# Decay matrices of a Mamba-2 mixer: segment sums of four heads from one matmul instead of eight

## The chip, the cores and the metric

The kernel runs on one core of a Trainium2 chip. Its engines are TensorE (PE in the profile), VectorE (DVE), ScalarE (ACT), GpSimd (POOL) and the DMA queue engine SyncE (SP). The metric is the device time of one execution in microseconds, the median of several.

## The reference: a Mamba-2 mixer and a mixture of experts

Input is 4 sequences of 512 tokens, 256 wide. A layer norm and the mixer come first, then a second layer norm and a routed feed-forward block with two shared experts and the best two of eight. The change touches only the mixer's decay matrices. The reference writes them so (8 heads):

```python
dA = jnp.transpose(dtc * A, (0, 3, 1, 2))
A_cum = jnp.cumsum(dA, -1)
Lmat = jnp.exp(_segsum(dA))      # exp(cs[l] - cs[s]) for s <= l, else 0
Y_diag = jnp.einsum('bclhn,bcshn,bhcls,bcshp->bclhp', Cc, Bc, Lmat, xd)
```

The reference cuts a sequence into chunks of 32 tokens; the kernel cuts it into 4 chunks of 128, which gives the same sums. For each chunk and each of 8 heads it needs a 128x128 matrix exp(cs[l] - cs[s]) with everything above the diagonal zero, 4 x 4 x 8 = 128 matrices in all. cs is the running sum of dA within the chunk.

## The kernel before

All orders are written out by hand: each engine has its own instruction stream, and semaphores (`wait_ge`, `then_inc`) tie them together. An engine takes its stream strictly in order, so an instruction that waits holds up all that stands behind it.

The mixer runs a batch (one sequence) as 4 chunks c = 0 to 3. `mixer(b, more)` on each engine holds one pass per chunk. While batch b is scanned, the front of batch b + 1 (norm, input projection, convolution, step sizes dt) is worked into the same passes: turns and norm at c = 0, `front_dt` and three features at c = 1, three features and two z tiles at c = 2, two z tiles at c = 3. Parts of the previous chunks also follow: `turn_gated` and `gated_high` one chunk behind, `project` two behind, `turn_second` and `router_logits` three behind. The last batch has no next front, and three drain passes follow it. Then come the shared experts and 39 routed tiles, which the change leaves alone.

The decay matrices of the next chunk are made in two halves of four heads, all in one PSUM bank, SEG:

- TensorE, `segments` (L1336): a matmul of the identity with `later` (0 on and below the diagonal, a huge negative number above it) fills the bank, 512 columns (L1341). Then each head adds its cs[l] on all partitions: the column of dA, broadcast 128 times as weights, against a triangle of ones. dA is split into `dah`, rounded to fp32r, and the remainder `dal`, and both are added: eight matmuls of 128 columns (L1345).
- ScalarE, `decays` (L570): four exponentials of 128x128, one a head, whose bias subtracts cs[s] (`ncs`) (L577).
- VectorE, `scores` (L894): `mt` = the eight matrices times C·B, 128x1024 (L898). TensorE's `scan` (L1397) uses it (L1403).

In a pass TensorE's order is: `from_state`, `skipped` (L1394), `turn_gated`, first half of `segments`, `project`, `new_state`, `scan`, second half of `segments`, `turn_x` and `products` of the next chunk, `turn_second`, then front work and `router_logits`.

At c = 3 the next batch's first chunk is prepared. TensorE's `front_sums` (L1329) forms the running sums and totals once dt is known (L1334 is its last matmul). ScalarE copies them (L559), VectorE negates and subtracts (L882, L884), ScalarE loads the exp table, does the exponentials, then loads the SiLU table and runs `front_silu`, the convolution's activation `xc` (L554), for which `turn_x(b + 1, 0)` (L1361) waits. VectorE's third pair of convolution taps (`front_taps`, L839) stands in this pass too, and GpSimd's `rstd_gated` (L422), `rstd_second`, `gated` (L417) and `decayed_x` (L402).

In the prologue VectorE builds three fp32r constants ahead of `front_norm(0)` (L822), then splits the input weights (L1010). Lines 1282 to 1284 are a helper, `three`, which writes a product as three fp32r matmuls (high x high, high x low, low x high).

## Time and profile before

| what | value |
|---|---|
| median of 3 runs (lowest, highest) | 769.7 us (768.44, 771.58) |
| profiled execution, span | 770.9 us |
| mean granted TensorE clock | 0.953 of full speed |
| TensorE matmuls, busy | 664.8 us, 86% |
| VectorE busy | 557.5 us, 72% |
| ScalarE busy | 448.7 us, 58% |
| GpSimd busy | 377.9 us, 49% |

The mixer takes about the first 285 us, the feed-forward part the rest. A row of the timeline has a start and a length, and in brackets how long the engine sat idle before it and what ended that. Matmuls overlap, so the time that one takes up on TensorE is the distance from its start to the next start, not its length. In the chain of waits a piece has the time that it added to the chain. The clock is a share of full speed: 1.00 is 2.4 GHz, 0.50 is 1.2 GHz.

### The profile page before, as it was taken

The page shows a single profiled execution, that of the slowest core. Times are in us where ns is not written, and L with a number is a line of the kernel's source. Part 1 is how long each engine was busy: PE and PEld are TensorE (multiplying, and loading weights), DVE is VectorE, ACT ScalarE, POOL GpSimd, SP SyncE. Part 2 cuts the span into 40 slices and gives each one's busy share as a digit, 9 for nine tenths or more (in the row PEclk, how much of TensorE's full clock was granted, in tenths as well). Part 3 has the DMA queues.
Part 4 walks back from the last instruction along what each step waited for, and adds up shares of the span by engine and source line. Part 5 has one row for each costly group of instructions (what it writes and reads, how often), then busy time and mean ns, then how long its engine had stood idle before and what let it go on. Part 6 is the DMA issues. An engine that isn't in the chain of part 4 may idle for free.

```text
span 770.9 us, 14934 instructions
## 1 busy us (share of the span) xinstructions
PE 664.8 (86%) x4295; PEld 594.5 (77%) x4295; DVE 557.5 (72%) x897; ACT 448.7 (58%) x909; POOL 377.9 (49%) x321
## 2 busy tenths in 40 slices
PE   3979989989988869999999987899888988898830
PEld 3668878878877758788888876888888888888830
DVE  5757767767766647775333347999999999999926
ACT  3755764673584343243232236888888888888812
POOL 1023244145225310044447725878777777778724
PEclk9989989999999959999999999999999999999965
DMA  9700000000000028012247005111111101110036
GB/s 320 256 0 1 8 16 8 8 8 14 7 7 14 8 69 375 1 55 82 82 172 231 0 16 219 41 41 34 34 41 41 35 33 41 41 41 33 28 113 234
DMA packets 30677, 54.14 MB, mean 70 GB/s; under 512 B 4525, under 2 KB 26836, under 8 KB 29236
## 3 DMA queue, kind: packets, MB, share of 16 engines
q1 hardware_dynamic: 25924, 40.49, 15.2%
q0 software_dynamic: 4432, 9.33, 3.5%
q10 hardware_dynamic: 288, 3.93, 1.3%
q8 instruction: 15, 0.25, 0.1%
q14 instruction: 18, 0.15, 0.1%
HBM read 35.08 MB, written 18.65 MB: 70 GB/s over the span
## 4 chain that ended last, share of the span: by engine, by line
PE 56%; DVE 16%; issue 12%; ACT 6%; DVEq 4%; DMA 3%; ACTq 1%; SPq 0%; POOL 0%
PE bank L1282 14%; PE bank L1284 12%; PE bank L1283 12%; DVE x2l L1209 5%; PE bank L1403 4%; PE bank L1345 3%; DVEq L1204 3%; DVE rhl L1219 2%; PE bank L1394 2%; PE bank L1378 2%; DMA wres<-experts_dram 1%; DVE res L1275 1%; PE bank L1386 1%; ACT xc L554 1%; PE bank L1341 1%
## 5 line engine op out<-in xcount | busy, mean ns | idle before, releaser
L1209 DVE TENSOR_TENSOR x2l<-wres,x2h 128x768 fp32r<-128x768 f32 x117 | 185.8, 1614 | 12.1 <-ACT x2h L749 11.4
L484 POOL TENSOR_TENSOR x2l<-wres,x2h 128x512 fp32r<-128x512 f32 (+1 forms) x78 | 153.3, 1966 | 70.9 <-ACT x2h L749 69.9
L749 ACT ACTIVATE x2h<-wres 128x768 fp32r (+2 forms) x195 | 155.7, 840 | 2.0 <-issue 1.3
L1282 PE MATMUL bank<-x2h,xsh 128*128 128x256 f32 (+1 forms) x312 | 103.0, 330 | 28.7 <-DVE xsl L1213 28.5
L1284 PE MATMUL bank<-x2h,xsl 128*128 128x256 f32 (+1 forms) x312 | 96.0, 308 | 0.0
L1283 PE MATMUL bank<-x2l,xsh 128*128 128x256 f32 (+1 forms) x312 | 95.7, 307 | 0.0
L1282 PEld LDWEIGHTS bank<-x2h,xsh 128*128 128x128 f32 x312 | 58.6, 188 | 38.2 <-issue 35.4
L472 POOL DMA_INDIRECT slot_x<-xg,slot_i x32 | 34.3, 1072 | 86.0 <-DVE slot_i L1146 47.3
L685 ACT ACTIVATE hh<-gate 128x512 fp32r<-128x512 f32 x40 | 25.3, 632 | 76.1 <-DVE gate L1042 72.4
L577 ACT ACTIVATE seg_e<-bank,sm 128x128 f32<-128x128 f32 x128 | 36.4, 368 | 50.5 <-PE bank L1345 50.4
L1282 PE MATMUL bank<-x2h,wh 128*128 (+1 forms) x160 | 63.8, 399 | 1.9 <-DVE wl L1163 1.7
L1283 PE MATMUL bank<-x2l,wh 128*128 (+1 forms) x160 | 63.5, 397 | 0.0
L489 POOL DMA_INDIRECT chosen_y<-ry,slot_rows x39 | 58.3, 1494 | 10.6 <-ACT ry L732 4.9
L1284 PE MATMUL bank<-x2h,wl 128*128 (+1 forms) x160 | 63.3, 396 | 0.0
L1282 PE MATMUL bank<-x2h,rhh 128*128 128x256 f32 x195 | 58.3, 299 | 2.4 <-DVE rhl L1219 2.2
L1042 DVE TENSOR_TENSOR gate<-gate,bank 128x512 f32<-128x512 f32 x40 | 27.4, 686 | 44.6 <-PE bank L1284 44.3
L1283 PEld LDWEIGHTS bank<-x2l,xsh 128*128 128x128 f32 x312 | 58.9, 189 | 0.0
L1284 PEld LDWEIGHTS bank<-x2h,xsl 128*128 128x128 f32 x312 | 58.7, 188 | 0.0
L839 DVE SCALAR_TENSOR_TENSOR acc<-xp,conv_s,acc 128x512 f32<-128x512 f32 x72 | 49.1, 746 | 9.6 <-ACT acc L534 9.6
L1284 PE MATMUL bank<-x2h,rhl 128*128 128x256 f32 x195 | 55.2, 283 | 0.0
L1283 PE MATMUL bank<-x2l,rhh 128*128 128x256 f32 x195 | 54.9, 281 | 0.0
L1044 DVE TENSOR_TENSOR hl<-gate,hh 128x512 fp32r<-128x512 f32 x40 | 27.7, 692 | 29.2 <-ACT hh L685 28.5
(237 smaller groups left out, 1864.2 us busy)
## 6 DMA issues: line engine op xcount, KB each, us to landing
wres<-experts_dram SPq DMA_DIRECT2D x8, 1920.0 KB, 13.1
slot_x<-zero SPq DMA_DIRECT2D x1, 4992.0 KB, 22.9
xg<-slot_x SPq DMA_DIRECT2D x38, 128.0 KB, 2.0
wres<-chosen_y SPq DMA_DIRECT2D x16, 256.0 KB, 5.3
wres<-experts_dram ACTq DMA_DIRECT2D x2, 1920.0 KB, 9.9
xn_d<-xn SPq DMA_DIRECT2D x16, 128.0 KB, 1.7
xg<-xn_d SPq DMA_DIRECT2D x8, 256.0 KB, 2.7
out_dram<-res SPq DMA_DIRECT2D x8, 256.0 KB, 3.6
```

What stands on the lines that cost most here:

```text
L472: pool.indirect_dma_start(slot_x, to_slot(k, t), xg[:, c, :], None).then_inc(xg_sent, 16)
L484: pool.tensor_tensor(piece(w_low, i), resident(e, i), piece(w_high, i).bitcast(F32), ALU.subtract).then_inc(w_low_ready[i], 1)
L489: pool.indirect_dma_start(chosen_y, bass.IndirectOffsetOnAxis(ap=slot_rows[:, n:n + 1], axis=0), ry[:], None).then_inc(ry_saved, 16)
L577: act.activation(seg_e[:, h, :], SEG[:, (h % 4) * P:(h % 4 + 1) * P], ACT.Exp, bias=ncs[:, c * HEADS + h:c * HEADS + h + 1]).then_inc(exp_ ...
L749: act.activation(piece(w_high, i), resident(e, i), ACT.Copy).then_inc(w_high_ready[i], 1)
L839: dve.scalar_tensor_tensor(acc[:, m, :], xp[:, m, w:w + SEQ], conv_w(m, w), acc[:, m, :], ALU.mult, ALU.add).then_inc(conv_step, 1)
L1044: dve.tensor_tensor(hl[:, i, :], gate[:, i % 2, :], hh[:, i, :].bitcast(F32), ALU.subtract).then_inc(hl_ready, 1)
L1209: dve.tensor_tensor(piece(w_low, i), resident(e, i), piece(w_high, i).bitcast(F32), ALU.subtract).then_inc(w_low_ready[i], 1)
L1282: pe.matmul(out, ah, bh, start=start, stop=False)
L1283: pe.matmul(out, ah, bl, start=False, stop=False)
L1284: return pe.matmul(out, al, bh, start=False, stop=stop)
L1403: last = pe.matmul(YB[:, h * HD:(h + 1) * HD], mt[:, h, :], xd[:, h * HD:(h + 1) * HD], start=False, stop=h == HEADS - 1)
```

## The change

For every batch, one fp32 matmul (`da4` against the triangle of ones, 128x128) now gives the running sums of all 32 chunk-and-head pairs as rows, four copies of them. A row group of 32 partitions stands for each copy: high part, low part, negated high part, negated low part. ScalarE takes the sums to SBUF twice (`cs_high` rounded to fp32r, and a signed copy), VectorE combines them into `cs_part` (`front_parts`). GpSimd then spreads them (`front_segments`): `seg_col` has, in its lower 64 partitions, the sums placed in the block of their head and zeros elsewhere; `seg_row` has, in its upper 64, the negated sums placed in their chunk. The other halves of both are constant selectors, built once in the prologue. One matmul of 128x512 with `seg_row` of the chunk as weights and four heads' columns of `seg_col` then yields cs[l] - cs[s] for four heads, on top of the mask matmul, and one exponential of 128x512 without a bias takes the place of four. `ncs`, `dah`, `dal` and `uptor` go. In the prologue VectorE writes a sign table with eight memsets, reduces a one-hot table (`cell`, from GpSimd) three times and makes two wide broadcast copies.

At c = 3, where the next batch's operands are being built, the segments of its first chunk move: the first half from ahead of `project` to behind `scan`, the second half to behind `turn_second`; on ScalarE `square` goes ahead of the first exponentials.

```diff
+            pool.memset(cell[:], 0.0).then_inc(cell_ready, 1)
+            pool.wait_ge(cell_ready, 1)
+            pool.affine_select(out=cell[:], in_=cell[:], compare_op=ALU.not_equal, fill=1.0, base=0,
+                               pattern=[[-HEADS, 4 * CH], [-1, HEADS]], channel_multiplier=1).then_inc(cell_ready, 1)
...
+            def front_segments(b):
+
+                pool.wait_ge(seg_step, 3 * b + 1)
+                pool.wait_ge(seg_ps, 2 * CH * b)
+                pool.wait_ge(diag_ready, 4)
+                lows, highs = slice(0, P // 2), slice(P // 2, P)
+                pool.tensor_tensor(seg_col[lows], of_head[lows].rearrange("p (h o) -> p h o", o=1).broadcast_to([P // 2, HEADS, P]),
+                                   cs_part[lows, 1, :].rearrange("p (o l) -> p o l", o=1).broadcast_to([P // 2, HEADS, P]), ALU.mult).then_inc(seg_step, 1)
+                pool.wait_ge(seg_step, 3 * b + 2)
+                pool.tensor_tensor(seg_row[highs], of_chunk[highs].rearrange("p (c o) -> p c o", o=1).broadcast_to([P // 2, CH, P]),
+                                   cs_part[highs, 1, :].rearrange("p (o l) -> p o l", o=1).broadcast_to([P // 2, CH, P]), ALU.mult).then_inc(seg_step, 1)
+                pool.wait_ge(seg_step, 3 * b + 3)
...
+                    if more and c == 3:
+                        front_segments(b + 1)
                     if one:
                         rstd_gated(*one)
...
+            def front_cs_high(b):
+                act.wait_ge(cs_ps, b + 1)
+                act.wait_ge(seg_step, 3 * b)
+                act.activation(cs_high[:], GBB[:, 320:320 + P], ACT.Copy).then_inc(csh_ready, 1)
+                act.activation(cs_part[:, 0, :], GBB[:, 320:320 + P], ACT.Copy, scale=sign[:, 0:1]).then_inc(csh_ready, 1)
...
             def decays(b, c, half):
                 n = b * CH + c
-                for h in range(4 * half, 4 * half + 4):
-                    if h % 4 == 0:
-                        act.wait_ge(seg_ps, 2 * n + half + 1)
-                        act.wait_ge(cs_step, 2 * b + 2)
-                        act.wait_ge(mt_ready, n)
-                    act.activation(seg_e[:, h, :], SEG[:, (h % 4) * P:(h % 4 + 1) * P], ACT.Exp,
-                                   bias=ncs[:, c * HEADS + h:c * HEADS + h + 1]).then_inc(exp_done, 1)
+                act.wait_ge(seg_ps, 2 * n + half + 1)
+                act.wait_ge(mt_ready, n)
+                act.activation(seg_e[:, 4 * half:4 * half + 4, :], SEG[:].rearrange("p (h l) -> p h l", h=4), ACT.Exp).then_inc(exp_done, 1)
...
                     if more and c == 3:
+                        front_cs_high(b + 1)
                         front_sums(b + 1)
                         gated_high(*one)
                         front_exps(b + 1)
+                        square(*one)
                         decays(*nxt, 0)
-                        square(*one)
...
-                dve.scalar_tensor_tensor(da, dt, -1.0, neg_a[:], ALU.mult, ALU.mult).then_inc(da_ready, 1)
-                dve.wait_ge(da_ready, 5 * b + 3)
-                dve.wait_ge(seg_ps, 2 * CH * b)
-                dve.tensor_copy(dah[:], da).then_inc(da_ready, 1)
-                dve.wait_ge(da_ready, 5 * b + 4)
-                dve.tensor_tensor(dal[:], da, dah[:].bitcast(F32), ALU.subtract).then_inc(da_ready, 1)
+                four = lambda ap: ap.rearrange("p (o n) -> p o n", o=1).broadcast_to([P, 4, CH * HEADS])
+                dve.scalar_tensor_tensor(da4[:].rearrange("p (o n) -> p o n", o=4), four(dt), -1.0, four(neg_a[:]), ALU.mult, ALU.mult).then_inc(da_ready, 1)
+
+            def front_parts(b):
+
+                dve.wait_ge(csh_ready, 2 * b + 2)
+                dve.wait_ge(seg_step, 3 * b)
+                dve.scalar_tensor_tensor(cs_part[:, 1, :], cs_high[:].bitcast(F32), sign[:, 1:2], cs_part[:, 0, :], ALU.mult, ALU.add).then_inc(seg_step, 1)
 
             def front_sums(b):
                 dve.wait_ge(cs_ready, b + 1)
-                dve.wait_ge(exp_done, CH * HEADS * b)
-                dve.tensor_scalar(ncs, cstot[:, 0:CH * HEADS], -1.0, None, ALU.mult).then_inc(cs_step, 1)
...
+            for q, (of_sum, of_high) in enumerate(((0.0, 1.0), (1.0, -1.0), (0.0, -1.0), (-1.0, 1.0))):
+                dve.memset(sign[q * 32:(q + 1) * 32, 0:1], of_sum).then_inc(table_ready, 1)
+                dve.memset(sign[q * 32:(q + 1) * 32, 1:2], of_high).then_inc(table_ready, 1)
...
+            dve.tensor_copy(seg_col[P // 2:P], of_head[P // 2:P].rearrange("p (h o) -> p h o", o=1).broadcast_to([P // 2, HEADS, P])).then_inc(diag_ready, 1)
+            dve.tensor_copy(seg_row[0:P // 2], of_chunk[0:P // 2].rearrange("p (c o) -> p c o", o=1).broadcast_to([P // 2, CH, P])).then_inc(diag_ready, 1)
             front_norm(0)
...
             def front_sums(b):
 
-                pe.wait_ge(da_ready, 5 * b + 5)
+                pe.wait_ge(da_ready, 3 * b + 3)
                 pe.wait_ge(gb_ready, CH * b)
-                pe.matmul(GBB[:, 256:256 + CH * HEADS], upto[:], da, start=True, stop=True)
...
+                pe.matmul(GBB[:, 320:320 + P], da4[:], upto[:],
+                          start=True, stop=True)
...
             def segments(b, c, half):
 
                 n = b * CH + c
-                pe.wait_ge(exp_done, HEADS * n + 4 * half)
-                pe.wait_ge(da_ready, 5 * b + 5)
+                pe.wait_ge(exp_done, 2 * n + half)
                 pe.matmul(SEG[:], identr[:], laterr[:].rearrange("p (o l) -> p o l", o=1).broadcast_to([P, 4, P]), start=True, stop=False)
-                for h in range(4):
-                    col = c * HEADS + half * 4 + h
-                    for part in (dah, dal):
-                        last = pe.matmul(SEG[:, h * P:(h + 1) * P], part[:, col:col + 1].broadcast_to([P, P]), uptor[:],
-                                         start=False, stop=h == 3 and part is dal)
-                last.then_inc(seg_ps, 1)
+                pe.wait_ge(seg_step, 3 * b + 3)
+                pe.matmul(SEG[:], seg_row[:, c, :], seg_col[:, 4 * half:4 * half + 4, :], start=False, stop=True).then_inc(seg_ps, 1)
...
-                    if nxt:
+                    if nxt and c < CH - 1:
                         segments(*nxt, 0)
...
                     if c < CH:
                         scan(b, c)
-                    if nxt:
+                    if nxt and c == CH - 1:
+                        segments(*nxt, 0)
+                    if nxt and c < CH - 1:
                         segments(*nxt, 1)
...
                     if more and c == 3:
+                        segments(b + 1, 0, 1)
                         front_z(b + 1, 2)
```

TensorE at c = 3 of the first batch, before, from the sums to the front work (bank is any PSUM bank; L1333, L1334 are `front_sums`, L1412 `turn_gated`, L1282 to L1284 with `wouth` `project`, L1403 `scan`, L1433 `turn_second`):

```order
L1334 MATMUL bank<-sm,ones 128x32
L1412 MATMUL bank<-ident,yg 128x128 x4
L1341 MATMUL bank<-laterr,identr 128x512
L1345 MATMUL bank<-uptor,dah 128x128
L1345 MATMUL bank<-uptor,dal 128x128
...
L1282 MATMUL bank<-wouth,ygh 128x256
...
L1403 MATMUL bank<-xd,mt 128x64 x8
L1341 MATMUL bank<-laterr,identr 128x512
L1345 MATMUL bank<-uptor,dah 128x128
...
L1433 MATMUL bank<-ident,xn 128x128 x2
L1282 MATMUL bank<-winh,xth 128x512
```

The same place now (L1377 to L1380 are `front_sums`, L1453 `turn_gated`, L1444 `scan`, L1386 and L1388 `segments`, L1474 `turn_second`):

```order
L1377 MATMUL bank<-upto,da 128x128
...
L1380 MATMUL bank<-da,ones 128x32
L1453 MATMUL bank<-ident,yg 128x128 x4
L1326 MATMUL bank<-wouth,ygh 128x256
...
L1444 MATMUL bank<-xd,mt 128x64 x8
L1386 MATMUL bank<-laterr,identr 128x512
L1388 MATMUL bank<-seg_col,seg_row 128x512
L1474 MATMUL bank<-ident,xn 128x128 x2
L1386 MATMUL bank<-laterr,identr 128x512
L1388 MATMUL bank<-seg_col,seg_row 128x512
L1326 MATMUL bank<-winh,xth 128x512
```

Both halves of the next chunk's segments now stand behind `scan`, with only `turn_second` between them, and ahead of the remaining z tiles.

GpSimd at c = 3 of the first batch, now (L415 and L418 are `front_segments`, L447 and L449 `rstd_gated`, L454 and L456 `rstd_second`, L442 `gated`):

```order
L415 TENSOR_TENSOR seg_col<-of_head,cs_part 64x1024
L418 TENSOR_TENSOR seg_row<-of_chunk,cs_part 64x512
L447 TENSOR_TENSOR var_y<-ms,eps 128x1
L449 TENSOR_TENSOR rstd_y<-var_y,power 128x1
L454 TENSOR_TENSOR var<-mv,eps 128x1
L456 TENSOR_TENSOR rstd<-var,power 128x1
L442 TENSOR_TENSOR yg<-y,zs 128x512
```

Before, the same place began with `rstd_gated`; the two spreading instructions now stand ahead of it.

ScalarE at the same place, now (`seg_e` is the exponential of a half, `sq` is `square`, `xc` the convolution's SiLU):

```order
L592 ACTIVATE cs_high<-bank 128x128
L593 ACTIVATE cs_part<-bank,sign 128x128
L587 ACTIVATE cstot<-bank 128x64
L626 ACTIVATE ygh<-bank 128x512
L599 ACT_TABLE_LOAD
L599 ACTIVATE ecstot<-cstot 128x64
...
L619 ACTIVATE sq,ms<-yg 128x512
L608 ACTIVATE seg_e<-bank 128x512
L633 ACTIVATE x2f<-bank 128x256
...
L608 ACTIVATE seg_e<-bank 128x512
...
L582 ACTIVATE xc<-acc 128x512 x6
```

Before, the row of `cstot` came first and the first four exponentials stood ahead of `sq`.

## Rows read from the trace of the kernel before

**Rows 1.** The page: busy time, share and count of each engine.
```profile
PE 664.8 (86%) x4295; PEld 594.5 (77%) x4295; DVE 557.5 (72%) x897; ACT 448.7 (58%) x909; POOL 377.9 (49%) x321
```
**Rows 2.** Windows: length, busy PE, PEld, DVE, ACT, POOL, clock, DMA; five chunks.
```profile
165.59:179.01 13.42, 12.41 (x83) 10.99 (x82) 10.57 (x22) 7.06 (x20) 6.35 (x10) 0.87 0.03 10
179.01:196.95 17.94, 17.77 (x111) 15.31 (x111) 11.02 (x19) 7.38 (x22) 7.72 (x8) 0.90 0.02 7
196.95:214.05 17.10, 17.10 (x106) 14.30 (x105) 14.37 (x26) 11.09 (x27) 3.79 (x5) 1.00 0.02 8
214.05:229.26 15.21, 12.58 (x90) 11.20 (x89) 9.57 (x22) 13.13 (x29) 4.56 (x5) 1.00 0.03 9
240.71:251.99 11.28, 10.15 (x77) 8.90 (x77) 7.46 (x12) 4.48 (x15) 5.96 (x8) 1.00 0.04 13
```
**Rows 3.** Groups by line, first 330 us: line, tiles, count | busy, mean ns | idle.
```profile
L577 ACT ACTIVATE seg_e<-bank,sm 128x128 f32<-128x128 f32 x128 | 36.4, 368 | 50.5 <-PE bank L1345 50.4
...
L532 ACT ACTIVATE xp<-bank 128x512 f32<-128x512 f32 x24 | 14.4, 599 | 17.8 <-PE bank L1284 17.2
```
**Rows 4.** Timeline of TensorE, third batch, second chunk: start, length, line, operands.
```profile
188.05 0.47 PE L1341 MATMUL bank<-laterr,identr 128*128 128x512 f32 x1
188.36 0.22 PE L1345 MATMUL bank<-uptor,dah 128*128 128x128 f32 x1
...
189.20 0.62 PE L1361 MATMUL bank<-ident,xc 128*128 128x128 f32 x4
...
192.23 0.39 PE L1283 MATMUL bank<-xtl,winh 128*128 128x512 f32 x1
192.46 0.40 PE L1284 MATMUL bank<-xth,winl 128*128 128x512 f32 x1
```
**Rows 5.** Timelines of VectorE and TensorE, third batch, first chunk.
```profile
173.95 0.69 DVE L923 COPY y<-bank 128x512 f32<-128x512 f32 x1 [0.58 <-PE bank L1403]
...
177.39 1.41 PE L1293 MATMUL bank<-ident,xn 128*128 128x128 f32 x7 [0.72 <-DVE xn L822]
```
**Rows 6.** Timelines of TensorE, VectorE, ScalarE at the end of the third batch.
```profile
215.94 0.39 PE L1334 MATMUL bank<-sm,ones 128*128 128x32 f32 x2
...
220.89 0.48 PE L1341 MATMUL bank<-laterr,identr 128*128 128x512 f32 x1
...
227.80 0.65 PE L1361 MATMUL bank<-ident,xc 128*128 128x128 f32 x4 [2.22 <-ACT xc L554]
...
220.72 4.06 DVE L839 SCALAR_TENSOR_TENSOR acc<-xp,conv_s,acc 128x512 f32<-128x512 f32 x6
...
224.19 1.28 ACT L554 ACT_TABLE_LOAD   x1
```
**Rows 7.** GpSimd: timeline of the third batch, and its routed-stage group by shape.
```profile
178.66 2.29 POOL L402 TENSOR_TENSOR xdd<-xd,sm 128x512 f32<-128x512 f32 x1 [1.47 <-DVE xd L892]
...
220.83 0.68 POOL L422 TENSOR_TENSOR var_y<-ms,eps 128x1 f32<-128x1 f32 x1 [14.21 <-ACT sq L589]
...
229.35 1.04 POOL L402 TENSOR_TENSOR xdd<-xd,sm 128x512 f32<-128x512 f32 x1 [2.19 <-DVE xd L892]
...
L484 POOL TENSOR_TENSOR x2l<-wres,x2h 128x1024 fp32r<-128x1024 f32 x39 | 101.5, 2603 | 69.7 <-ACT x2h L749 69.7
```
**Rows 8.** Timelines of VectorE and TensorE in the prologue and first chunk.
```profile
7.75 1.38 DVE L822 TENSOR_SCALAR xn<-res,mv,rstd 128x256 f32<-128x256 f32 x4 [1.16 <-issue]
10.52 2.84 DVE L1010 TENSOR_TENSOR winl<-w_in_s,winh 128x2576 fp32r<-128x2576 f32 x1 [1.38 <-ACT w_dt L517]
...
47.16 1.23 DVE L898 TENSOR_TENSOR mt<-seg_e,gb 128x1024 f32<-128x1024 f32 x1 [5.46 <-ACT seg_e L577]
...
45.75 2.02 PE L1394 MATMUL bank<-diag_d,xc 128*128 128x128 f32 x8
```
**Rows 9.** Chain of work that ended last: start, length, piece.
```profile
165.65 2.01 PE bank L1394 x8
...
229.43 0.89 PE bank L1394 x8
```

More of the change, by code:

```diff
@@ L86, in program @@
         laterr = mb("laterr", [P, P], F32R)
-        uptor = mb("uptor", [P, P], F32R)
         identr = mb("identr", [P, P], F32R)
+        cell = mb("cell", [P, 4 * CH, HEADS])
+        of_group = mb("of_group", [P, 4 * CH])
+        of_head = mb("of_head", [P, HEADS])
+        of_chunk = mb("of_chunk", [P, CH])
+        sign = mb("sign", [P, 2])
+        da4 = mb("da4", [P, 4 * CH * HEADS])
+        cs_high = mb("cs_high", [P, P], F32R)
+        cs_part = mb("cs_part", [P, 2, P])
+        seg_row = mb("seg_row", [P, CH, P], F32R)
+        seg_col = mb("seg_col", [P, HEADS, P], F32R)
         diag_d = mb("diag_d", [P, XT, P])
@@ L110, in program @@
         sm = mb("sm", [P, 16, CH * HEADS])
-        dtx, nab, te, u1, rem, ru, cor, lnu, sp, dt, da, ncs, dend, dte, dt_low = (sm[:, i, :] for i in range(15))
+        dtx, nab, te, u1, rem, ru, cor, lnu, sp, dt, dend, dte, dt_low = (sm[:, i, :] for i in range(13))
         cstot = mb("cstot", [P, 2 * CH * HEADS])
         ecstot = mb("ecstot", [P, 2 * CH * HEADS])
-        dah = mb("dah", [P, CH * HEADS], F32R)
-        dal = mb("dal", [P, CH * HEADS], F32R)
         seg_e = mb("seg_e", [P, HEADS, P])
@@ L237, in program @@
             sem(n) for n in ("y_ps", "y1_ready", "y2_ready", "yg_ready", "ms_ready", "vary_ready", "rstdy_ready", "ygt_ps", "ygh_ready", "ygl_ready", "attn_ps"))
+        cell_ready, table_ready, csh_ready, seg_step = (sem(n) for n in ("cell_ready", "table_ready", "csh_ready", "seg_step"))
         x1_ready, mv2_ready, rstd2_ready, xn2_ready, x2t_ps, x2f_ready, x2h_ready, x2l_ready, lg_ps, lg_ready = (
@@ L449, in _ @@
             front_rstd(0)
+            front_segments(0)
             decayed_x(0, 0)
@@ L666, in _ @@
             front_silu(0)
+            front_cs_high(0)
             front_sums(0)
@@ L968, in mixer @@
                     if more and c == 3:
+                        front_parts(b + 1)
                         front_sums(b + 1)
@@ L1027, in _ @@
             front_taps(0, 2)
+            front_parts(0)
             front_sums(0)
```

22 lines of the change are left out of this document (14 added, 8 removed).

## The prediction

> **What bounds the kernel now.** I read the page's busy shares first: TensorE is busy 86% of 770.9 us and every other engine 72% or less [rows 1]. The change lies in the mixer alone, so I read windows there, one per chunk [rows 2]. In the third batch TensorE is busy 17.77 of 17.94 us at c = 1 and all 17.10 us at c = 2: there every microsecond of its work sets the end. At c = 0 it is busy 12.41 of 13.42 and at c = 3 12.58 of 15.21: there something else ends a wait. In the drain batch a chunk takes 11.28 us, TensorE 10.15 of it. The groups by line give the price of the exponentials [rows 3], the timelines the distance between matmuls [rows 4] and what ends TensorE's waits: at c = 0 the norm of the next batch on VectorE, 0.72 us before the turns at 177.39 [rows 5]; at c = 3 the activation xc, 2.22 us before turn_x at 227.80 [rows 6].
>
> **What a half of segments costs.** Before, the mask matmul starts at 188.05 and what follows the eight head matmuls at 189.20: 1.15 us a half, 0.31 to the first head matmul at 188.36 and 0.84 for eight [rows 4]. The new half is the mask matmul (0.31) and one of 512 columns. Matmuls of that width in fp32r follow each other in 0.23 us (192.23 to 192.46) [rows 4], so 0.54 us. A half saves 0.61, a chunk 1.22; 32 halves would save 19.5. ScalarE's four exponentials at 0.37 each, overlapping to 1.14 a half, become one of 128x512, for which the copy out of PSUM of that size stands, 0.60 [rows 3]: about 0.5 off the latency of a half.
>
> **Where it counts, by chunk.**
> - c = 1 and c = 2, three batches each: TensorE has no gap, so 1.22 each, 6 x 1.22 = 7.3 us.
> - c = 0 of the second and third batch: the first half stands ahead of scan, for whose end VectorE waits 0.58 us before it copies y and begins the norm [rows 5]. The wait can shrink by 0.53 or so and the norm, then the turns, come earlier by that. The second half's saving falls into the wait for the norm. 2 x 0.53 = 1.1 us.
> - The last batch, c = 0 to 2: both halves are TensorE work in a chunk that it fills but for 1.13 us of 11.28 [rows 2]; in that gap router_logits waits for ScalarE, which does the second half's exponentials first. TensorE's own turns fill most of the time that these lose, so I give ScalarE 0.2 of its 0.5. 3 x (1.22 + 0.2) = 4.3 us.
> - c = 3, three times, is the new wait, below. First sum: 7.3 + 1.1 + 4.3 = 12.7 us.
>
> **The new chain at c = 3.** Before, the sums are ready at 215.94 + 0.39 = 216.3 [rows 6]. Now an fp32 matmul 128 wide comes ahead, two records of the eight that take 0.89 in the chain, so 0.22 [rows 9]: 216.55. ScalarE makes two copies of 128x128, at most 0.37 each by the exponentials of that size [rows 3]: 217.3. VectorE combines them, some 0.3: 217.6. GpSimd idles then (its rstd_gated comes at 220.83) and starts at 217.7. Its 512-wide product over broadcast operands took 1.04 with no one in the way and 2.29 beside VectorE [rows 7]; I count columns alone, so that half the partitions save nothing. So the 1024-wide one is bounded by 2.1 and 4.6, and I take the 2.60 mean of the routed stage's 1024-wide group [rows 7]; the 512-wide one by 1.04 and 2.29, and I take 1.7, one VectorE tap of waiting. The operands are ready at 217.7 + 2.6 + 0.1 + 1.7 = 222.1, with ends at 220.9 and 224.7.
> TensorE is there earlier: the second half started at 220.89 [rows 6]; with the first half's 1.15 gone from ahead of it and 0.22 added it is 220.0, with the mask 220.3. It waits 1.8 us. Queued behind that wait are turn_second, both z tiles, the logits and turn_x; the z tiles and turns wait for nothing else. Then: product 0.5, exponential 0.6, hand-overs 0.1: 223.3; second half 0.31 + 0.5, exponential 0.6: 224.8 for the SiLU table, which stood at 224.19 [rows 6]. xc and turn_x follow it, so a boundary costs 0.6 us (from -0.6 to +3.2 with the ends above): three, 1.8 us. The z tiles, 3.3 us with the logits, end about 227.4 and meet turn_x at 228.4, so they are covered; that cover goes first if the operands come later. The delayed rstd_gated and rstd_second end near 225.3, when VectorE's taps (220.72 to 224.78) are just done: no cost.
>
> **The port.** GpSimd's 512-wide product at 178.66 took 2.29 while VectorE ran the 1024-wide scores, and 1.04 at 229.35, having started first; the one-column add at 220.83 took 0.68 amid six back-to-back taps [rows 7, 6], so GpSimd did get its turn between two of them. The Trainium skill (SBUF — State Buffer, "Who interferes with whom") says that an operation of VectorE with two SBUF inputs and one of GpSimd that reads SBUF exclude each other for a whole instruction, the first comer keeping the port. By these rows the trace agrees on the whole-instruction block; how GpSimd fares against a run of taps is what my second and third rival turn on.
>
> **The prologue.** VectorE gets eight tiny memsets, three reductions and two broadcast copies ahead of the norm. The copies are 1024 and 512 wide; 1024 wide costs 1.23 [rows 8], so 1.8 for both, and the small ones some 1.2: 3.0 us. VectorE idles 1.16 there before 7.75; the norm is 1.8 late and ends near 11.0, while the weight split waits for ScalarE until 10.52 anyway [rows 8]. So 0.5 us (bounds 0 and 1.8).
> The first chunk's chain has no other work to hide in: ScalarE's two copies, VectorE, then GpSimd without contention 2.1 + 1.1 put the first product near 45, and turn_x and products, issued long before until now, are queued behind it. I get scores at 48.6 where they stood at 47.16; TensorE's first chunk starts at 47.8 where it stood at 45.75, at the low clock, as 2.02 for its eight records shows [rows 8]. One half saved there gives 0.6 back: 1.5 us late (0.3 to 2.5). Together 2.0.
>
> **Sum.** 12.7 - 1.8 - 2.0 = 8.9 us. The profiled execution took 770.9, which is 1.2 above the median; so 762.0 for it and 760.8 against the median of 769.7: I say 761.
>
> **The rivals.**
> - *Every half counts.* GpSimd is quick and TensorE's stall at c = 3 falls into the wait for xc: all 19.5 us less 0.5 for the tables, 751. For it: TensorE's 86%. Against: the waits at c = 0 and c = 3 that TensorE does not set [rows 5, 6]. 0.12.
> - *The second spread waits out the taps.* The six taps start at 220 and run to 224; if GpSimd gets no turn, the operands come at 225.1, 3.0 later, 9.0 in all: nothing is left, 770. Against: 0.68 at 220.83. 0.08.
> - *Slower: both spreads wait out the taps.* If front_parts is late, or the first spread is not started when the taps are, the operands come at 224 + 2.6 + 1.1 = 227.7, 5.6 late a boundary, 16.8 in all: 769.7 - 8.9 + 16.8 = 778. It decides from 3 us a boundary on (no gain), from 4.3 on the kernel is measurably slower. Against: taps start only after add_mixer, more than 1 us behind front_parts. 0.06.
> - *The clock.* Skipped takes 2.01 us in the chain after one boundary and 0.89 after the next [rows 9]; the chunk at 165.59 ran at 0.87 [rows 2], which is 13.42 x 0.13 = 1.7 us. More gaps on TensorE may bring that at each boundary, 3 x 1.7 = 5.1: 766. 0.09.
>
> **Chances and range.** The forecast, 757 to 764.5 by itself (fast or slow spreads move it 3.6 down or 3.5 up), has 0.65. Half a per cent, 3.85 us, is about what a measurement tells from no change: 765.9 is the bound. Faster: 0.65 + 0.12 + half of the clock's 0.09 = 0.82; same 0.12; slower 0.06. The range from 753 to 767 leaves out most of the first rival and the two port rivals: 2 in 10.
>
> **What would show it.** In the changed trace a half of segments takes 0.54 from mask to next start and one exponential 0.6; c = 1 and c = 2 are 1.2 shorter each, drain chunks 9.9 us; at the end of each batch TensorE waits 1 to 3 us for GpSimd's second spread, which starts about a tap late, and the SiLU table stands within 1 us of its old distance from the sums. The prediction is wrong if GpSimd's two spreads together take over 6 us, if the clock drops to half after each boundary, or if c = 1 and c = 2 shrink less than TensorE's work, which would mean that VectorE or ScalarE had been just behind.

## The result

The changed kernel takes 756.4 us (median of 4 runs, 756.3 to 757.1); the kernel before, run beside it, 770.2 (4 runs, 768.4 to 771.6). The ratio is 0.9825, with a 95% interval of 0.9805 to 0.9844: 13.9 us faster. The forecast was 8.9 us, 761, with a range of 753 to 767.

### The profile page after: what moved, and what is told of

Its sections match the earlier page's. It is cut to its first block, busy times and chain, and to the rows that moved or that the text cites. A ratio compares the mean times of both kernels' runs of the same rounds, so it can differ in the third digit from the quotient of the medians.

```text
span 754.7 us, 14412 instructions
## 1 busy us (share of the span) xinstructions
PE 647.0 (86%) x4079; PEld 574.2 (76%) x4079; DVE 560.6 (74%) x901; ACT 435.2 (58%) x821; POOL 390.6 (52%) x331
## 4 chain that ended last, share of the span: by engine, by line
PE 56%; DVE 17%; issue 12%; ACT 5%; DVEq 4%; DMA 2%; POOL 2%; SPq 0%; ACTq 0%; POOLq 0%
PE bank L1326 14%; PE bank L1328 13%; PE bank L1327 12%; DVE x2l L1253 5%; PE bank L1444 3%; DVEq L1248 3%; PE bank L1435 2%; DVE rhl L1263 2%; PE bank L1419 2%; ACT xc L582 1%; PE bank L1427 1%; DVE res L1319 1%; PE bank L1388 1%; PE bank L1386 1%; DVE xsl L1257 1%
## 5 line engine op out<-in xcount | busy, mean ns | idle before, releaser
L1326 PE MATMUL bank<-x2h,xsh 128*128 128x256 f32 (+1 forms) x312 | 103.5, 332 | 28.3 <-DVE xsl L1257 28.3
L1326 PEld LDWEIGHTS bank<-x2h,xsh 128*128 128x128 f32 x312 | 59.0, 189 | 37.4 <-issue 34.7
L1326 PE MATMUL bank<-x2h,wh 128*128 (+1 forms) x160 | 63.5, 397 | 2.0 <-DVE wl L1207 1.7
L1326 PE MATMUL bank<-x2h,rhh 128*128 128x256 f32 x195 | 58.4, 300 | 2.3 <-DVE rhl L1263 2.2
L871 DVE SCALAR_TENSOR_TENSOR acc<-xp,conv_s,acc 128x512 f32<-128x512 f32 x72 | 51.5, 778 | 9.4 <-ACT acc L562 9.4
L755 ACT ACTIVATE rhh<-bank 128x384 fp32r<-128x384 f32 x78 | 33.8, 434 | 26.3 <-PE bank L1639 26.3
```

Source lines behind the costliest of these rows:

```text
L755: act.activation(rhh[:, off // P:(off + w) // P, :], bank[4 + half][:, 0:w].rearrange("p (i t) -> p i t", t=P), ACT.Copy).then_inc(rhh_rea ...
L871: dve.scalar_tensor_tensor(acc[:, m, :], xp[:, m, w:w + SEQ], conv_w(m, w), acc[:, m, :], ALU.mult, ALU.add).then_inc(conv_step, 1)
L1326: pe.matmul(out, ah, bh, start=start, stop=False)
```

## The profile after

The first two rows of the page: the span, and busy time, share and count of each engine.

```profile
span 754.7 us, 14412 instructions
...
PE 647.0 (86%) x4079; PEld 574.2 (76%) x4079; DVE 560.6 (74%) x901; ACT 435.2 (58%) x821; POOL 390.6 (52%) x331
```

TensorE does 216 matmuls less and 17.8 us less of (overlapping) work [rows 1]; GpSimd has 12.7 us more.

Windows of the changed kernel, one per chunk, cut where `skipped` starts (the first product of `diag_d` and `xc` on TensorE): c = 0 to 3 of the third batch, then c = 1 of the last batch. After the length stand busy time (and count) of PE, PEld, DVE, ACT and POOL, then the granted clock.

```profile
159.12:172.71 13.59, 11.96 (x71) 9.93 (x71) 11.43 (x23) 7.22 (x16) 7.10 (x10) 0.88 0.03 10
172.71:187.28 14.57, 14.57 (x97) 12.61 (x96) 11.03 (x20) 6.23 (x16) 6.96 (x8) 1.00 0.03 9
187.28:203.34 16.06, 16.03 (x93) 12.97 (x92) 14.38 (x28) 10.01 (x18) 3.80 (x5) 1.00 0.02 8
203.34:217.03 13.69, 11.26 (x76) 9.71 (x75) 9.68 (x17) 11.74 (x25) 7.39 (x8) 0.99 0.03 10
228.35:238.10 9.75, 8.85 (x62) 7.46 (x61) 7.27 (x12) 3.40 (x10) 5.95 (x8) 1.00 0.05 15
```

[Rows 2] are cut up to 1.7 us earlier in places, so their lengths are not set against these. c = 1 of the third batch of the kernel before, cut in the same way (to 0.06 us):

```profile
180.75:197.87 17.12, 16.95 (x111) 15.04 (x110) 10.09 (x18) 7.07 (x20) 5.98 (x8) 0.95 0.02 8
```

TensorE still fills c = 1 and c = 2, now with 97 and 93 matmuls where there were 111 and 106 [rows 2]; the two busiest chunks are shorter by what it no longer does, and c = 1 also by the clock, 1.00 where 0.95 stood. For the whole mixer the starts of `skipped` give, in us from one to the next:

| stretch (`skipped` to `skipped`) | before | after | change |
|---|---|---|---|
| start to first chunk | 45.75 | 47.58 | +1.83 |
| first batch c = 0, 1, 2, 3 | 11.83, 14.02, 16.66, 14.72 | 11.66, 13.02, 15.40, 13.57 | -0.17, -1.00, -1.26, -1.15 |
| second batch | 14.84, 16.22, 17.09, 14.46 | 13.44, 14.57, 16.06, 13.82 | -1.40, -1.65, -1.03, -0.64 |
| third batch | 15.10, 17.12, 17.10, 14.35 | 13.59, 14.57, 16.06, 13.69 | -1.51, -2.55, -1.04, -0.66 |
| last batch, c = 0, 1, 2 | 11.29, 11.27, 11.28 | 11.32, 9.75, 9.75 | +0.03, -1.52, -1.53 |
| sum to c = 3 of the last batch | 263.10 | 247.85 | -15.25 |

The profiled executions differ by 770.9 - 754.7 = 16.2 us, somewhat more than the medians; 15.25 of it arises ahead of c = 3 of the last batch. What lies behind that point, and no edit below touches, took 506.9 us in this profile, 507.8 in that of before and 503.1 to 505.8 in those of the experiments. Why it differs stays open, but a difference of two whole times can hold up to 4 us that do not come from the edit.

The end of the third batch, timelines of TensorE, ScalarE, VectorE and GpSimd (start, length, line; in brackets the idle time before and what ended it):

```profile
204.59 0.39 PE L1380 MATMUL bank<-da,ones 128*128 128x32 f32 x2
...
209.30 0.51 PE L1388 MATMUL bank<-seg_col,seg_row 128*128 128x512 f32 x1 [0.41 <-POOL seg_row L418]
...
215.51 0.65 PE L1402 MATMUL bank<-ident,xc 128*128 128x128 f32 x4 [1.14 <-ACT xc L582]
...
205.10 0.28 ACT L592 ACTIVATE cs_high<-bank 128x128 fp32r<-128x128 f32 x1 [0.16 <-PE bank L1380]
205.27 0.36 ACT L593 ACTIVATE cs_part<-bank,sign 128x128 f32<-128x128 f32 x1
...
211.89 1.28 ACT L582 ACT_TABLE_LOAD   x1
...
208.23 4.88 DVE L871 SCALAR_TENSOR_TENSOR acc<-xp,conv_s,acc 128x512 f32<-128x512 f32 x6
...
206.24 1.89 POOL L415 TENSOR_TENSOR seg_col<-of_head,cs_part 64x1024 fp32r<-64x1024 f32 x1 [10.54 <-DVE cs_part L911]
208.21 1.04 POOL L418 TENSOR_TENSOR seg_row<-of_chunk,cs_part 64x512 fp32r<-64x512 f32 x1
```

L1380 is the last matmul of the sums, L592 and L593 ScalarE's two copies, L415 and L418 GpSimd's two spreads, L1388 the new product, L582 the load of the SiLU table, L1402 `turn_x`. From the end of the sums, 204.59 + 0.39 = 204.98, to the table it is 6.91 us. Before, it was 224.19 - 216.33 = 7.86 [rows 6]. The new chain through GpSimd is there, but the stretch is 0.95 shorter and not longer; TensorE waits 0.41 us for it, and 1.14 for `xc` where it was 2.22 [rows 6].

A half of segments in the second batch (mask matmul, product, the `turn_x` that follows it):

```profile
108.46 0.47 PE L1386 MATMUL bank<-laterr,identr 128*128 128x512 f32 x1
108.77 0.39 PE L1388 MATMUL bank<-seg_col,seg_row 128*128 128x512 f32 x1
109.00 0.60 PE L1402 MATMUL bank<-ident,xc 128*128 128x128 f32 x4
```

0.31 and 0.23, 0.54 together, against 1.15 [rows 4].

The prologue: the norm and the weight split on VectorE; the first product and `skipped` on TensorE.

```profile
8.59 1.36 DVE L854 TENSOR_SCALAR xn<-res,mv,rstd 128x256 f32<-128x256 f32 x4
10.41 2.84 DVE L1053 TENSOR_TENSOR winl<-w_in_s,winh 128x2576 fp32r<-128x2576 f32 x1 [0.45 <-ACT w_dt L545]
...
44.64 0.80 PE L1388 MATMUL bank<-seg_col,seg_row 128*128 128x512 f32 x1 [6.79 <-POOL seg_row L418]
...
47.58 1.91 PE L1435 MATMUL bank<-diag_d,xc 128*128 128x128 f32 x8
```

The norm runs 0.84 later than in [rows 8], behind the tables, and the weight split still starts at 10.41 where it started at 10.52. The tables cost nothing. The wait for GpSimd does: TensorE stood 6.79 us before its first product.

## Experiments

Each kernel below is the changed kernel with the edit shown. Times are medians; those of the kernel before, run beside each set, were 770.1 to 770.8, and each ratio is to that neighbour. "The changed kernel" is 756.4; by the ratios a difference to it comes out up to 1 us otherwise. The profiled execution of an edit is one of its runs, not the median.

**Eight narrow products again (e1).** TensorE's saving is undone; all else stays, but that VectorE copies the zero matrix once in the prologue.

```diff
-                pe.matmul(SEG[:], seg_row[:, c, :], seg_col[:, 4 * half:4 * half + 4, :], start=False, stop=True).then_inc(seg_ps, 1)
+                for h in range(4):
+                    for part in range(2):
+                        last = pe.matmul(SEG[:, h * P:(h + 1) * P], zeror[:] if part else seg_row[:, c, :], seg_col[:, 4 * half + h, :],
+                                         start=False, stop=h == 3 and part == 1)
+                last.then_inc(seg_ps, 1)
```

> The one 512-wide product of a half is made again from eight 128-wide ones (four with the real operands, four with a zero matrix as weights, which adds nothing), so a half's TensorE time goes back to about 1.15 us while the operands, the exponential and the order stay as in the changed kernel. Theory A (a half's 0.61 us counts wherever TensorE is on the chain, double in the stretches at half clock, and twice in the serial chain at c = 3): c = 1 and 2 lose 7.3, c = 0 some 2.8, the last batch 3.7, the three boundaries 3.6, the prologue 3: about 20 us slower than the changed kernel, near 777. Rival B (only the full-clock stretches without gaps count, the rest falls into waits): about 11 us slower, near 767.

Measured 771.5, ratio to before 1.0009 (0.9988 to 1.0030): 15.1 us slower than the changed kernel, and no faster than the one before. First the mask, the first and the last of the eight narrow products, then the window of c = 0 of the second batch, as above:

```profile
118.89 0.48 PE L1389 MATMUL bank<-laterr,identr 128*128 128x512 f32 x1
119.21 0.22 PE L1393 MATMUL bank<-seg_col,seg_row 128*128 128x128 f32 x1
...
119.94 0.28 PE L1393 MATMUL bank<-seg_col,zeror 128*128 128x128 f32 x1
...
104.99:117.64 12.65, 11.64 (x85) 9.81 (x84) 11.25 (x23) 6.98 (x16) 7.20 (x10) 1.00 0.04 12
```

The same chunk of the changed kernel:

```profile
101.23:114.67 13.44, 11.80 (x70) 9.79 (x70) 11.20 (x23) 7.09 (x16) 7.04 (x10) 0.89 0.03 11
```

The narrow products stand 0.10 apart, the half is back at its old price. So the whole net gain of the change rests on these matmuls. Neither theory had the size right: 15 lies between 20 and 11. The profiled run was a fast one, 768.0, and its mixer is 13.5 longer than the changed kernel's up to c = 3 of the last batch. Chunk by chunk the busy ones go back to the times of before (14.02, 16.67, 16.22, 17.09, 16.22, 17.10 at c = 1 and 2: +7.6), the boundaries give 3.6, the last batch 2.3, the prologue 2.1. But c = 0 does not lose the 2.8 that I expected; over the three batches it even gains 2.0, as less of it ran at half clock: 1.00 in the window above against 0.89, over the whole run 0.962 against 0.954. That the added matmuls kept the clock up is not shown: e3 below has as few as the changed kernel, and its c = 0 of the first batch took 9.83 against 11.66.

**Four exponentials again (e2).**

```diff
-                act.activation(seg_e[:, 4 * half:4 * half + 4, :], SEG[:].rearrange("p (h l) -> p h l", h=4), ACT.Exp).then_inc(exp_done, 1)
+                for h in range(4):
+                    last = act.activation(seg_e[:, 4 * half + h, :], SEG[:, h * P:(h + 1) * P], ACT.Exp)
+                last.then_inc(exp_done, 1)
```

> Only ScalarE's part is undone: four exponentials of 128x128 a half instead of one of 128x512, 0.5 us longer. Theory A: it counts where the half is waited for in series, twice at each of three boundaries (3.0) and in the prologue (1.0), little in the drain (0.2 a chunk, 0.6), nothing elsewhere: 4 to 5 us slower, near 761. Rival B: ScalarE's latency is hidden everywhere, 756 to 757. Rival C: it counts in every half, 16 us, 772.

Measured 757.5 (0.9841, 0.9818 to 0.9865): 1.1 us slower, which the intervals do not tell from the changed kernel. In the trace the three boundaries are 0.38, 0.53 and 0.29 longer and the prologue 0.57, 1.8 us in places where the half is waited for in series; the rest is clock (c = 1 of the third batch +1.27, c = 0 of the last -1.56). That is the pattern of theory A at less than half its size, and ScalarE's timeline at the end of the third batch says why:

```profile
213.01 0.79 ACT L609 ACTIVATE seg_e<-bank 128x128 f32<-128x128 f32 x4 [1.30 <-PE bank L1390]
...
214.61 0.79 ACT L609 ACTIVATE seg_e<-bank 128x128 f32<-128x128 f32 x4 [0.26 <-PE bank L1390]
```

Four exponentials without a bias take 0.79 together; with one they took 1.14, 0.37 each [rows 3]. Joining them saves 0.19 a half, against the 0.60 of one exponential of 128x512. The larger part came with the bias going: ScalarE's two copies of 128x128 above, one semaphore increment each, took 0.28 without an operand from SBUF and 0.36 with one (`sign`). The four exponentials of before also had an increment each and those here one for four, which no run sets apart.

**Each spread twice (e3).** GpSimd does each product twice, with a wait in between.

```diff
+                pool.tensor_tensor(seg_col[lows], of_head[lows].rearrange("p (h o) -> p h o", o=1).broadcast_to([P // 2, HEADS, P]),
+                                   cs_part[lows, 1, :].rearrange("p (o l) -> p o l", o=1).broadcast_to([P // 2, HEADS, P]), ALU.mult).then_inc(twice, 1)
+                pool.wait_ge(twice, 2 * b + 1)
...
+                pool.tensor_tensor(seg_row[highs], of_chunk[highs].rearrange("p (c o) -> p c o", o=1).broadcast_to([P // 2, CH, P]),
+                                   cs_part[highs, 1, :].rearrange("p (o l) -> p o l", o=1).broadcast_to([P // 2, CH, P]), ALU.mult).then_inc(twice, 1)
+                pool.wait_ge(twice, 2 * b + 2)
```

> GpSimd does each of its two spreading products twice, 1.9 + 1.05 and two hand-overs, 3.1 us more a batch. Theory A: at the end of a batch and in the prologue TensorE waits for the second spread with nothing behind it to hide in, so 4 x 3.1 = 12.4 us slower, near 769; after the first, unhindered spread the extra ones meet the convolution taps of VectorE and show whether GpSimd gets its turn between them. Rival B: the stall falls into the wait for xc at the end of the batch: at most 3 to 4 us slower, 760.

Measured 769.2 (0.9979, 0.9955 to 1.0002): 12.9 us slower, the size of theory A; that it is so near is partly luck, as will be seen. Nothing hides GpSimd's chain. GpSimd, VectorE and TensorE at the end of the third batch, and the window of that chunk with its clock:

```profile
222.15 1.89 POOL L419 TENSOR_TENSOR seg_col<-of_head,cs_part 64x1024 fp32r<-64x1024 f32 x1
224.12 1.37 POOL L422 TENSOR_TENSOR seg_row<-of_chunk,cs_part 64x512 fp32r<-64x512 f32 x1
225.57 1.37 POOL L425 TENSOR_TENSOR seg_row<-of_chunk,cs_part 64x512 fp32r<-64x512 f32 x1
...
222.17 7.32 DVE L878 SCALAR_TENSOR_TENSOR acc<-xp,conv_s,acc 128x512 f32<-128x512 f32 x6
...
227.00 0.79 PE L1395 MATMUL bank<-seg_col,seg_row 128*128 128x512 f32 x1 [4.17 <-POOL seg_row L425]
...
217.28:235.43 18.15, 13.32 (x76) 11.22 (x75) 13.19 (x17) 11.73 (x25) 10.60 (x9) 0.81 0.02 7
```

The spreads that meet the six taps (L878 here) take 1.89 and 1.37, so GpSimd loses 0.33 at most to a tap; it is VectorE that pays: 7.32 for six taps that took 4.06 [rows 6]. Three of the six met a spread, one after the other, and took 2.43, 1.52 and 1.53 each where the others took 0.74, so each lost 0.2 to 0.3 less than the spread takes alone. The wait of 4.17 is also followed by a lower clock, 0.81 over the chunk: the boundaries are 4.4 longer each for 3.8 of later operands, the prologue 3.7; c = 0 of the first and last batch run faster at full clock (9.83 and 9.76), c = 0 and 1 between them slower. Up to c = 3 of the last batch this profile is 16.9 longer than the changed kernel's (264.70 against 247.85), and what lies behind that point, where the edit does nothing, 2.9 shorter. The 12.9 of the medians is the sum of a loss in the mixer larger than the 12.4 expected and of gains that theory A does not have.

**The old order at c = 3 (e4), and the same with its wait filled (e9).**

```diff
-                    if nxt and c < CH - 1:
+                    if nxt:
                         segments(*nxt, 0)
...
-                    if nxt and c == CH - 1:
-                        segments(*nxt, 0)
-                    if nxt and c < CH - 1:
+                    if nxt:
                         segments(*nxt, 1)
...
-                        segments(b + 1, 0, 1)
```

> TensorE's old order at c = 3: first half of segments ahead of project, second half ahead of turn_second. Theory A: TensorE then waits some 4 us for GpSimd with project and scan queued behind, and the second half comes about 1.9 us later than now: 3 x 1.9 = 5.7 us slower, 762 (760 to 765). Rival B: the wait is the same chain in either order, 756 to 757.

Measured 771.4 (1.0017, 1.0006 to 1.0028): 15.0 us slower. With merged matmuls and the old order the change would have been worth nothing. I had expected 5.7. TensorE at the end of the third batch, and the window:

```profile
217.23 0.39 PE L1380 MATMUL bank<-da,ones 128*128 128x32 f32 x2
...
221.94 0.79 PE L1388 MATMUL bank<-seg_col,seg_row 128*128 128x512 f32 x1 [3.62 <-POOL seg_row L418]
222.53 0.41 PE L1326 MATMUL bank<-wouth,ygh 128*128 128x256 f32 x1
...
227.64 0.48 PE L1386 MATMUL bank<-laterr,identr 128*128 128x512 f32 x1
...
215.98:235.21 19.23, 13.74 (x76) 12.21 (x75) 8.87 (x17) 11.73 (x25) 7.07 (x8) 0.78 0.02 7
```

TensorE waits 3.62 us for GpSimd ahead of `project` (L1326) and `scan` (L1444), and then does `project` and most of `scan` at half clock: from the product at 221.94 to the second half at 227.64 it takes 5.7, where 3.47 does at full clock (e9 below). To tell these two apart, e9 fills the wait with fourteen more mask matmuls, whose result the last one overwrites:

```diff
+                if fill:
+                    for _ in range(fill):
+                        pe.matmul(SEG[:], identr[:], laterr[:].rearrange("p (o l) -> p o l", o=1).broadcast_to([P, 4, P]), start=True, stop=True)
...
-                        segments(*nxt, 0)
+                        segments(*nxt, 0, 14 if c == CH - 1 else 0)
```

> The old TensorE order at c = 3 again, but its wait of 3.6 us for GpSimd is filled with fourteen repeats of the mask matmul (0.23 each, 3.2 us; the last one stands, so nothing changes in the bank). Theory A (the old order costs twice, once by the chain, project and scan behind the wait, once because they run at half clock after it, 5.1 instead of 3.25 us): the clock stays up and each boundary is about 2 us shorter than in the old-order kernel, 6 us in all, near 765. Rival B (the clock follows from something else, or the loss is all chain): 771, no faster.

Measured 761.0 (0.9879, 0.9858 to 0.9901): 10.4 us faster than e4, without one useful instruction more.

```profile
212.17 0.39 PE L1380 MATMUL bank<-da,ones 128*128 128x32 f32 x2
...
212.78 3.46 PE L1388 MATMUL bank<-laterr,identr 128*128 128x512 f32 x14
...
216.88 0.51 PE L1391 MATMUL bank<-seg_col,seg_row 128*128 128x512 f32 x1 [0.41 <-POOL seg_row L418]
...
220.35 0.48 PE L1389 MATMUL bank<-laterr,identr 128*128 128x512 f32 x1
```

From the product at 216.88 to the second half at 220.35 it is now 3.47. The chunks at c = 3 are 16.40, 16.85 and 16.65 long against 18.34, 20.40 and 19.23 in e4 and 13.57, 13.82, 13.69 in the changed kernel. Their clock is 1.00, where it was 0.86, 0.75 and 0.78. So the old order costs twice, by the clock that falls while TensorE waits and by what is queued behind the wait. The shares are less sure: by the medians 10.4 of the 15.0 us go with the filling and 4.6 stay, by the three chunks of the profiles 8.1 go and 8.8 stay. The latter is 2.9 a boundary, more than the 1.9 that I had worked out: the second half's product comes 2.3 later than in the changed kernel, and VectorE's taps, which stand behind an addition that waits for `project`, start 7.6 us after the sums' end where they started 3.25 after it. The move of the two halves saves both parts.

**Spreads behind the norm's small instructions (e5).** On GpSimd, `front_segments` moves behind `rstd_gated` and `rstd_second`, into VectorE's taps.

```diff
-                    if more and c == 3:
-                        front_segments(b + 1)
                     if one:
                         rstd_gated(*one)
                     if two:
                         rstd_second(*two)
+                    if more and c == 3:
+                        front_segments(b + 1)
```

> GpSimd's two spreading products move behind rstd_gated and rstd_second at c = 3, so they start about 2 to 3 us later and run wholly beside VectorE's six convolution taps. Theory A (GpSimd gets its turn after one tap each, as in the kernel with doubled spreads, where a 512-wide product took 1.37 instead of 1.04): the operands come some 4 to 5 us later, TensorE waits that long and comes back at half clock, 5 to 7 us a boundary, 15 to 21 us slower than the changed kernel, 772 to 777. Rival B (a run of taps keeps GpSimd out until it ends): the operands come after the taps, 7 us or more later, beyond 780. Rival C (the wait is covered): 757.

Measured 772.9 (1.0036, 1.0024 to 1.0048): 16.5 us slower, theory A's total; the boundaries are 6.2 us longer each. GpSimd, VectorE and TensorE at the end of the third batch:

```profile
225.35 2.04 POOL L415 TENSOR_TENSOR seg_col<-of_head,cs_part 64x1024 fp32r<-64x1024 f32 x1
227.48 1.37 POOL L418 TENSOR_TENSOR seg_row<-of_chunk,cs_part 64x512 fp32r<-64x512 f32 x1
...
222.25 5.70 DVE L871 SCALAR_TENSOR_TENSOR acc<-xp,conv_s,acc 128x512 f32<-128x512 f32 x6
...
228.90 0.80 PE L1388 MATMUL bank<-seg_col,seg_row 128*128 128x512 f32 x1 [5.99 <-POOL seg_row L418]
```

Both spreads meet taps and take 2.04 and 1.37, against 1.89 and 1.04. The operands are late because they start late, not because the taps keep GpSimd out: the first spread starts 6.3 us after the sums' end, 5.1 later than in the changed kernel and not the 2 to 3 that I expected, as `rstd_gated` ahead of it waits for ScalarE's `sq`.

**What is needed first, first (e6).** The same operands in four pieces: heads 0 to 3, chunk 0, heads 4 to 7, chunks 1 to 3.

```diff
+                spread(seg_col[lows, 0:4, :], of_head[lows, 0:4], low_part, 4)
+                spread(seg_row[highs, 0:1, :], of_chunk[highs, 0:1], high_part, 1)
+                spread(seg_col[lows, 4:8, :], of_head[lows, 4:8], low_part, 4)
+                spread(seg_row[highs, 1:4, :], of_chunk[highs, 1:4], high_part, 3)
...
-                pe.wait_ge(seg_step, 3 * b + 3)
+                pe.wait_ge(seg_step, 5 * b + (3 + half if c == 0 else 5))
```

> GpSimd builds the same operands in four pieces, what the first half of the first chunk needs ahead of the rest: heads 0 to 3, chunk 0, heads 4 to 7, chunks 1 to 3; TensorE waits for each half's own pieces. Theory A: TensorE's wait of 0.4 us at each boundary goes, and the chain behind it comes 0.5 earlier (1.5 for three); in the prologue the first product comes 1.6 earlier: 2 to 3 us faster than the changed kernel, near 753.5. Rival B: the two extra hand-overs on GpSimd and their share of VectorE's port take it back, 756 to 757.

Measured 749.5 (5 runs, 747.5 to 751.2; 0.9745, 0.9732 to 0.9758): 6.9 us faster than the changed kernel. The first two pieces on GpSimd, the mask and the product on TensorE, end of the third batch:

```profile
201.89 1.03 POOL L418 TENSOR_TENSOR seg_col<-of_head,cs_part 64x512 fp32r<-64x512 f32 x1 [10.48 <-DVE cs_part L918]
203.00 0.40 POOL L418 TENSOR_TENSOR seg_row<-of_chunk,cs_part 64x128 fp32r<-64x128 f32 x1
...
204.14 0.48 PE L1393 MATMUL bank<-laterr,identr 128*128 128x512 f32 x1
204.46 0.39 PE L1395 MATMUL bank<-seg_col,seg_row 128*128 128x512 f32 x1
```

The operands are there before the mask is through, and the 0.41 us wait is gone. The boundaries are 13.03, 13.03 and 12.93 long, 2.1 less in all where I expected 1.5, and the first chunk starts at 46.11, 1.5 earlier, near the 1.6 expected. The rest, above these 3.6, is clock again: c = 0 of the first batch took 9.80 instead of 11.66 and of the last 9.75 instead of 11.32, in the profiled run. Window of the first:

```profile
46.11:55.91 9.80, 7.87 (x49) 5.91 (x48) 8.59 (x17) 3.28 (x7) 4.95 (x6) 1.00 0.01 2
```

**The prologue's order (e7), both (e8), and a filled gap (e10).** e7 puts `turn_x` and `products` of the first chunk ahead of its segments; e8 is e6 with the same edit:

```diff
-            segments(0, 0, 0)
             turn_x(0, 0)
             products(0, 0)
+            segments(0, 0, 0)
             segments(0, 0, 1)
```

e10 is e6 with four matmuls ahead of `turn_x` for c = 0 of the second to the last batch, into the bank that it overwrites, so that most of the wait for `xc` is filled:

```diff
-                if c == 0:
-                    pe.wait_ge(xc_ready, CF * b + XT)
...
+                    if c == 0:
+                        for _ in range(4):
+                            pe.matmul(XTB[:], identr[:], laterr[:].rearrange("p (o l) -> p o l", o=1).broadcast_to([P, 4, P]), start=True, stop=True)
...
+                if c == 0:
+                    pe.wait_ge(xc_ready, CF * b + XT)
```

> Only the prologue's order on TensorE changes: turn_x and products of the first chunk ahead of its segments, into the 7 us in which TensorE waits for GpSimd. Theory A: 1.3 us of queued work leaves the chain, scores comes about 0.9 earlier: 0.5 to 1.3 us faster, near 755.5. Rival B: another wait (scores, xdd) ends at the same time, no change.

> Both of the last two changes. Theory A: they add up, 3 to 4 us faster than the changed kernel, near 752.5. Rival B: in the prologue one covers the other, and it is no faster than the four pieces alone.

> The kernel with four urgent-first spreads, with four mask matmuls into the bank that turn_x writes next, where TensorE waits 1.1 us for xc at the end of a batch. Theory A (that gap is what puts the next batch's first chunk at half clock): the first chunk of the second and third batch comes 1.2 us shorter each, 2 to 2.5 us faster than the kernel without the filling, near 747. Rival B (the clock is set by more than this gap): no change, 749.5, or slower if the filling outlasts the wait.

e7: 754.7 (0.9795, 0.9776 to 0.9814), 1.7 faster than the changed kernel in the median, with intervals that overlap; the first chunk starts 0.74 earlier. e8: 750.0 (0.9756, 0.9735 to 0.9777), no faster than e6. Its first chunk starts at 46.34, 0.2 later than in e6, and runs at a clock of 0.78 where e6 had 1.00:

```profile
46.34:58.12 11.78, 10.18 (x49) 7.67 (x47) 8.79 (x17) 3.27 (x7) 5.05 (x6) 0.78 0.01 1
```

e10: 750.1 (0.9740, 0.9716 to 0.9764), no faster than e6 either, though c = 0 of the third batch did come out at full clock and 1.3 us shorter than e6's 13.70:

```profile
156.59:169.02 12.43, 10.46 (x70) 8.50 (x70) 11.35 (x23) 7.10 (x16) 7.17 (x10) 1.00 0.03 11
```

In the second batch the slow stretch came a little later instead, in c = 0 and 1 (14.18 and 15.95 against 13.53 and 14.58). Filling a gap of one microsecond removed the slow stretch in the third batch and in the second made it later and longer; in all nothing was gained. What exactly decides where it falls stays open.

## Why the prediction came out as it did

The direction, the place of the new wait and the price of a half held. The sum did not: 8.9 us forecast, 13.9 by the medians and 15.25 in the profiled mixer. The new chain, c = 0 and c = 1 gave more than forecast and the last batch less, and the clock, which the sum had at nothing, has a part in each.

- *The price of a half* was right: 0.54 where 1.15 stood.
- *c = 1 and c = 2*: 7.3 forecast, 8.5 measured. e1 gives the price of the matmuls alone: with the narrow products back, the six chunks took the times of before (to 0.01 us) but for c = 1 of the third batch, 16.22 against 17.12. So c = 1 of the second and third batch lose 1.65 by the matmuls, where 1.22 was forecast, and the other 0.90 of the third is clock, 0.95 over the window before and 1.00 now. c = 1 of the first batch and c = 2 of the later two give less, 1.00 to 1.04. Why the worth of a half differs so stays open.
- *c = 0*: 1.1 forecast, 2.9 measured in the second and third batch. The failing step is "the wait can shrink by 0.53": it has no term for the clock, though the start of these chunks runs at half clock [rows 2, 9]. The two chunks before, cut at `skipped`:

```profile
102.98:117.82 14.84, 13.84 (x84) 11.95 (x84) 11.40 (x23) 7.99 (x22) 7.30 (x10) 0.85 0.04 12
165.59:180.69 15.10, 14.09 (x85) 11.64 (x85) 12.25 (x25) 8.29 (x23) 8.03 (x10) 0.84 0.03 9
```

The length times what the clock lacks to 1 is an estimate of what it costs: 2.2 and 2.4 us before, 1.5 and 1.6 now (0.89 and 0.88 in the windows above). So some 0.75 of each gain is clock, and 0.7 is left, near the 0.53.
- *The new chain at c = 3* was the largest miss: 1.8 us lost was forecast, 2.45 gained measured, of which 1.15 come in the first batch and most of that is clock (its window went from 0.92 to 0.99), and 0.64 and 0.66 in the others. TensorE waited 0.41 where I had 1.8. I took GpSimd at 2.6 + 1.7, the mean of a stage with contention and one tap of waiting. It took 1.89 + 1.04 = 2.93 in every batch, the lower bound for the second and below it for the first, as the first was through before the taps and the second began 0.02 ahead of the first tap, which paid in its place (4.88 for the six). That it won so closely was luck, but of little worth: behind a tap it would have lost 0.33, as in e3. And ScalarE's two copies stood 0.17 apart, 0.53 from start to end, not 0.74. Operands were ready 4.3 us after the sums' end; I had 5.6 after it. e3 and e5 showed that the sensitivity assumed, one microsecond of boundary for one of GpSimd, holds and, once the wait is long, is exceeded through the clock. The span given for the forecast had a slip of its own: the chain's upper end, 3.2 a boundary against 0.6, moves three boundaries 7.8 us up and not 3.5.
- *The last batch*: 4.3 forecast, 3.0 measured. Two chunks came out at 9.75, where I had 9.86, but c = 0 ran partly at half clock (0.86 in its window, 1.6 us by the same estimate) and kept its 11.3 us.
- *The prologue*: 2.0 forecast, 1.8 measured to the first chunk. The split was off: the tables cost nothing instead of 0.5.

Of the rivals, "every half counts" (751) did not happen, and e6 came near its time by another way. "The second spread waits out the taps" and the slower one are refuted by e3 and e5: amid back-to-back taps a spread was delayed by 0.33 at most. The Trainium skill (SBUF — State Buffer, "Who interferes with whom") states that a VectorE operation with two SBUF inputs, as a tap is, and a GpSimd one that reads SBUF exclude each other for a whole instruction. The taps of e3 agree with the block in the main: one that met a spread of 1.89 us took 2.43 instead of 0.74. The rows also show the turn-taking: with both engines always ready, GpSimd got the port after one tap. "The clock" was the rival to watch. It had 0.09 and a price of 5.1 us for more gaps; it was not forecast as a cost that the order at c = 3 avoids, which e4 and e9 put at 8 to 10 us. That order was part of the change; the move of `square` on ScalarE, which was too, was not undone in any run, and its share stays open.

## What to carry to other kernels

When work on the bounding engine is replaced by operands that another engine builds, the place of the new wait in the bounding engine's queue is worth as much as the work saved: here 15 us by the matmuls and 15 us by the order, and the change would be nothing with either undone. Put the wait behind all that does not need it, and let the helper produce first what is consumed first (7 us more here, of which the shorter chain makes 3.6). Price savings at the clock that the stretch runs at, and expect a longer wait on TensorE to cost its own length and the half-clock work after it.
